# A causal attention layer with a mixture of experts: the second query chunk's key tiles taken in the order 0, 4, 1, 5, 2, 6, 3, 7 in place of 0 to 7

## The chip, the cores and the metric

The kernel runs on one core of a Trainium2 chip. The metric is the device time of one execution in microseconds (us). Five engines work side by side, each through its own list of instructions in order: TensorE (PE in the profile), VectorE (DVE), ScalarE (ACT), GpSimd (POOL) and SyncE (SP), which here only issues transfers. They wait for each other through semaphores.

## The reference

A batch of four sequences of 1024 tokens, 128 wide, goes through an attention layer with a small feed-forward part and then through a mixture of eight experts, each followed by a layer norm. What matters here is the attention, 16 heads of 8 dimensions:

```
q = l2_normalise(rms_norm(x) @ Wq); k = l2_normalise(rms_norm(x) @ Wk); v = rms_norm(x) @ Wv
attn = (q @ k.T + rel_bias[bucket(distance)]) * scale      # per head
attn = where(key before query, attn, -1e6)
attn = softmax(attn)
y = (attn @ v) @ Wo + x
```

The bucket of the relative position changes only over the first 112 distances; farther keys all have the last bucket. The mask is causal and strict.

## The kernel before, in words

The attention of one sequence is a list of 48 blocks, `BLOCKS`. A block is (g, qc, j): a quad of four heads g (0 to 3), a chunk of 512 queries qc (0 or 1) and a tile of 128 keys j. Chunk 0 sees key tiles 0 to 3, chunk 1 sees 0 to 7, so a quad is 12 blocks: positions 0 to 3 are chunk 0, positions 4 to 11 are chunk 1. In what follows "tile 3" is key tile j=3 of the second chunk, "quad 1" is g=1, and positions count inside a quad.

For the second chunk the tiles differ. Tiles 0, 1 and 2 are far from all its queries: their bias is constant, folded into the scores by extra rows. Tiles 3 to 7 are near: VectorE adds the bias and the mask to a strip of scores in PSUM, `near`, line 1287 (240 columns for each of four heads; 112 for tile 3) or line 1292 (tiles 6 and 7, two heads in one instruction). Tiles 5, 6 and 7 also lose the queries ahead of the keys: 384, 256 and 128 columns are left. Tiles 6 and 7 are packed, two heads in one PSUM bank, so they have two units of work where the others have four.

Per block four engines' programs do the following, each in the order of the list:

- TensorE: the four score matmuls of block i (line 620), then the probabilities times values of block i-1 ("PV", line 637), then whatever stage work the table `STAGES` gives to position i, then the scores of block i+1. Scores go to five PSUM banks in turn (`SCORE_SLOTS`), so the last of four scores waits until the third exponential of the block ahead has been taken.
- VectorE: the near adds of block i if it has any, then stage work of position i, then the near adds of block i+1.
- ScalarE: the exponentials of block i (line 905), each of which waits for its near add, or for the scores alone where the block is far; then stage copies of position i.
- GpSimd: only stage work.

Stage work is the rest of the layer: while sequence v is in attention, the projections and normalisation of sequence v+1 ("A" stages) and the output projection, feed-forward and routing of sequence v-1 ("C" stages) are spread over the 48 positions by hand:

```
    (16, "qkv", 7), (16, "h", 3), (16, "qk_n", 0), (16, "split", 0), (16, "split", 1), (16, "qk_square", 1),
    (28, "z", 5), (28, "qk_n", 1), (28, "z", 6), (28, "split", 5), (28, "z", 7),
    (40, "logits", 1), (40, "shift_logits", 0), (40, "route", 0),
    (41, "route", 1), (41, "route", 2),
```

The first number is the index of the block in the list: 16, 28 and 40 are position 4 of quads 1, 2 and 3, so they stand at the first block of the second chunk. The kernel's function `round_(v, a, b, c)` of each engine runs one sequence; round 0 has no C stages, but VectorE cuts the first sequence's queries and keys into bf16 parts there (`LATE_SPLITS`, blocks 3 to 13); rounds 1 and 2 have A and C stages; round 3 has no A stages. Four rounds of 48 blocks run from 53 us to 498 us of the profiled execution; the experts follow.

PV of a chunk adds up in one PSUM bank over its tiles: the first one listed clears it (j == 0), the last one closes it (j == 7). Semaphore counts go by position in the list.

Of the kernel before, what the change touches and what calls it, by code (L numbers as in the profile page):

```python
# [29 lines left out]
QUADS = HEADS // GROUP  # L30
PAIRS = HEADS // 2
CHUNK = 512
QCHUNKS = SEQ // CHUNK
CT = CHUNK // P
# [7 lines left out]
REPEATS = 16  # L42


BLOCKS = [(g, qc, j) for g in range(QUADS) for qc in range(QCHUNKS) for j in range(CT * (qc + 1))]
NBLK = len(BLOCKS)
NSTEP = GROUP * NBLK

# [6 lines left out]
def heads_of(qc, j):  # L55


    return [(0, 2), (1, 3)] if CHUNK - first_col(qc, j) <= CHUNK // 2 else [(h,) for h in range(GROUP)]


UNITS = [(i, hs) for i, (g, qc, j) in enumerate(BLOCKS) for hs in heads_of(qc, j)]
UNIT_OF = {(i, h): u for u, (i, hs) in enumerate(UNITS) for h in hs}
# [7 lines left out]
RD_COUNT = [sum(2 if m % QCHUNKS == 0 else 1 for m in range(n + 1)) for n in range(NCHUNK)]  # L70
LAST = [max(i for i in range(NBLK) if BLOCKS[i][0] * QCHUNKS + BLOCKS[i][1] == n) for n in range(NCHUNK)]
QUAD0 = [min(i for i in range(NBLK) if BLOCKS[i][0] == g) for g in range(QUADS)]


def near_cols(qc, j):

    lo = P * j - CHUNK * qc
    return max(lo, 0), min(lo + NEAR, CHUNK), max(-lo, 0)
# [6 lines left out]

IS_NEAR = [near_cols(*BLOCKS[i][1:])[0] < near_cols(*BLOCKS[i][1:])[1] for i, _ in UNITS]
NEAR_COUNT = np.cumsum(IS_NEAR).tolist()
# [122 lines left out]
QUAD_STEPS = 2 * SPLIT_STEPS  # L210
LATE_SPLITS = {i: [] for i in range(len(BLOCKS))}
for quad, blocks in ((1, (3, 4, 4, 5, 5)), (2, (5, 6, 7, 8, 9)), (3, (10, 11, 11, 12, 13))):
# [1458 lines left out]
```

## Time and profile before

| what | value |
|---|---|
| runs | 771.35 us median of 3 (771.3 to 775.82) |
| the profiled execution's own time | 774.6 us |
| its span, first to last instruction | 772.8 us |
| busy: PE, DVE, ACT, POOL | 659.5, 505.4, 480.7, 272.5 us |
| mean granted TensorE clock | 0.935 of full speed |

Times in the rows are microseconds from the span's start. A timeline row is one instruction or several alike in a run, with its start and the time to the end of the last; the bracket says how long the engine sat idle before it and what ended that. Busy shares are averages over stages with different limits; what bounds a place is read from the waits there.

### The profile page before, as it was taken

The page shows a single profiled execution, that of the slowest core. Times are in us where ns is not written, and L with a number is a line of the kernel's source. Part 1 is how long each engine was busy: PE and PEld are TensorE (multiplying, and loading weights), DVE is VectorE, ACT ScalarE, POOL GpSimd, SP SyncE. Part 2 cuts the span into 40 slices and gives each one's busy share as a digit, 9 for nine tenths or more (in the row PEclk, how much of TensorE's full clock was granted, in tenths as well). Part 3 has the DMA queues.
Part 4 walks back from the last instruction along what each step waited for, and adds up shares of the span by engine and source line. Part 5 has one row for each costly group of instructions (what it writes and reads, how often), then busy time and mean ns, then how long its engine had stood idle before and what let it go on. Part 6 is the DMA issues. An engine that isn't in the chain of part 4 may idle for free.

```text
span 772.8 us, 13909 instructions
## 1 busy us (share of the span) xinstructions
PE 659.5 (85%) x4813; PEld 354.8 (46%) x4813; DVE 505.4 (65%) x1370; ACT 480.7 (62%) x1112; POOL 272.5 (35%) x228
## 2 busy tenths in 40 slices
PE   3528878889999999998999998989998999899960
PEld 1302212223332433342433343356665999898950
DVE  3858897666998856989856467613432566868653
ACT  2118677788776878777868878641432665475651
POOL 3400120103303175203173004461470455676752
PEclk9759899999998999999989999999999999999995
DMA  7854401380002570001670000250011223342513
GB/s 199 100 105 83 83 1 28 50 142 1 2 1 28 107 135 8 2 7 23 110 137 1 1 1 2 71 204 1 1 53 43 62 71 95 93 133 71 148 39 109
DMA packets 108739, 49.21 MB, mean 64 GB/s; under 512 B 74660, under 2 KB 103886, under 8 KB 108654
## 3 DMA queue, kind: packets, MB, share of 16 engines
q1 hardware_dynamic: 104066, 39.16, 25.2%
q0 software_dynamic: 4352, 8.99, 3.4%
q8 instruction: 38, 0.62, 0.4%
q14 instruction: 31, 0.25, 0.1%
q10 hardware_dynamic: 252, 0.19, 0.1%
HBM read 20.06 MB, written 12.53 MB: 42 GB/s over the span
## 4 chain that ended last, share of the span: by engine, by line
PE 50%; DVE 23%; ACT 14%; DMA 5%; issue 5%; SPq 2%; POOL 1%; DVEq 0%; ACTq 0%
ACT probs L905 12%; PE ps L637 11%; PE ps L825 6%; PE ps L833 5%; PE ps L620 5%; PE ps L760 4%; PE ps L753 4%; PE ps L669 3%; DVE ps L1287 3%; PE ps L708 3%; PE ps L702 2%; DVE ps L1292 2%; DMA picked<-kt_mem,qt_mem 2%; PE ps L649 2%; DVE mem L1155 1%
## 5 line engine op out<-in xcount | busy, mean ns | idle before, releaser
L905 ACT ACTIVATE probs<-ps 128x512 f32<-128x512 f32 (+2 forms) x640 | 309.1, 572 | 114.8 <-DVE ps L1287 67.7
L637 PE MATMUL ps<-probs,v_one 128*9 128x512 f32 (+3 forms) x1536 | 169.1, 514 | 19.7 <-ACT probs L905 16.1
L620 PE MATMUL ps<-qt_mem,kt_mem 64*128 64x512 bf16 (+3 forms) x768 | 128.2, 341 | 33.3 <-DMA qt_mem<-mem 22.6
L1287 DVE TENSOR_TENSOR ps<-ps,mem 128x240 f32<-128x240 f32 (+1 forms) x320 | 100.1, 381 | 24.3 <-PE ps L620 23.4
L1107 POOL DMA_INDIRECT picked<-kt_mem,qt_mem x72 | 81.7, 1135 | 76.2 <-DVE kt_mem L1537 71.0
L620 PEld LDWEIGHTS ps<-qt_mem,kt_mem 64*128 64x128 bf16 x768 | 33.0, 94 | 152.5 <-ACT probs L905 96.0
L1063 POOL DMA_INDIRECT rows<-stage,idx x64 | 61.8, 966 | 67.6 <-DVE idx L1403 49.3
L1292 DVE TENSOR_TENSOR ps<-ps,mem 128x256 f32<-128x256 f32 (+1 forms) x128 | 63.7, 543 | 33.3 <-PE ps L620 32.9
L637 PEld LDWEIGHTS ps<-probs,v_one 128*9 128x9 f32 x1536 | 23.7, 89 | 76.0 <-ACT probs L905 50.1
L1537 DVE TENSOR_SCALAR kt_mem<-ps,qt_mem 128x128 f32<-128x128 f32 x72 | 25.2, 350 | 46.2 <-PE ps L833 45.9
L939 ACT ACTIVATE mem<-ps,kt_mem 128x128 f32<-128x128 f32 x144 | 40.7, 374 | 17.2 <-PE ps L825 17.2
L891 ACT ACTIVATE probs<-ps,s_b 128x512 f32<-128x512 f32 x32 | 22.0, 687 | 46.8 <-PE ps L753 46.8
L983 POOL TENSOR_TENSOR v_one<-qkv,ones_f 128x256 f32<-128x256 f32 x16 | 11.2, 705 | 89.7 <-PE ps L637 88.7
L1019 POOL TENSOR_TENSOR a_work<-qkv 128x1024 f32<-128x1024 f32 x8 | 18.3, 2288 | 61.8 <-ACT qkv L868 61.8
L825 PE MATMUL ps<-mem,kt_mem 128*128 128x128 f32 x288 | 38.6, 277 | 1.5 <-DVE mem L1532 1.4
L833 PE MATMUL ps<-kt_mem,mem 128*128 128x128 f32 x288 | 38.1, 276 | 0.6 <-ACT mem L939 0.6
L1042 POOL TENSOR_TENSOR y<-c_work 128x1024 f32<-128x1024 f32 x4 | 7.6, 1892 | 87.8 <-DVE c_work L1350 87.8
L669 PE MATMUL ps<-w_qkv,qk_n 128*128 128x384 f32 x64 | 32.9, 619 | 4.8 <-DVE o_tok L1313 4.0
L825 PEld LDWEIGHTS ps<-mem,kt_mem 128*128 128x128 f32 x288 | 35.0, 192 | 3.0 <-DVE kt_mem L1517 2.5
L708 PEld LDWEIGHTS ps<-w,h_t 128*128 128x128 f32 x256 | 30.1, 192 | 13.3 <-issue 8.4
L702 PE MATMUL ps<-c_t,w 128*128 128x512 f32 x64 | 33.8, 625 | 2.1 <-DVE y L1342 1.2
L760 PE MATMUL ps<-s_w,probs 128*128 128x128 f32 x256 | 32.1, 287 | 3.9 <-ACT probs L891 2.7
(211 smaller groups left out, 1069.9 us busy)
## 6 DMA issues: line engine op xcount, KB each, us to landing
qt_mem<-rows SPq DMA_DIRECT2D x72, 65.0 KB, 1.9
mem<-in_moe_w SPq DMA_DIRECT2D x2, 2048.0 KB, 13.1
xs<-in_x SPq DMA_DIRECT2D x4, 512.0 KB, 6.9
x_all<-picked SPq DMA_DIRECT2D x8, 256.0 KB, 3.1
out<-xs SPq DMA_DIRECT2D x8, 256.0 KB, 2.8
mem<-bias_line SPq DMA_DIRECT2D x8, 240.0 KB, 9.9
qkv<-picked SPq DMA_DIRECT2D x6, 256.0 KB, 3.4
picked<-kt_mem,qt_mem POOLq DMA_INDIRECT x72, 2.4
```

Source lines behind the costliest of these rows:

```text
L620: nc.tensor.matmul(ps[:, BANK_SCORES + unit % SCORE_SLOTS, cols], k_t[part, g, j // CT, at_k:at_k + P], q_t[part, g, qc, at_q + lo:at_q + ...
L637: mm = nc.tensor.matmul(ps[32 * h:32 * h + HD + 1, BANK_O, lo:CHUNK], v_one[:, 2 * g + h // 2, j, h % 2, :], probs[:, unit % PROB_SLOTS, a ...
L669: nc.tensor.matmul(bank[:, 0:3 * E], x_t[:, P * n:P * (n + 1)], w_qkv[:], start=True, stop=True).then_inc(a_full, 1)
L708: last = nc.tensor.matmul(tile_cols(bank, t), h_t[:, c, P * t:P * (t + 1)], w_2[:, c, :], start=(c == 0), stop=(c == FC - 1))
L760: last = nc.tensor.matmul(tile_cols(ps[:, BANK_O, :], t), sh_h[:, c, P * t:P * (t + 1)], s_w2[:, c, :], start=(c == 0), stop=(c == FC - 1))
L825: last = nc.tensor.matmul(ps[:, k % HBUF, SLOTS * c:SLOTS * (c + 1)], x_w[k % WBUF][:, P * c:P * (c + 1)], x_xt[:, k % XTBUF, :], start=Tr ...
L833: last = nc.tensor.matmul(ps[:, 4 + k % 2, 0:E], x_h[:, k % HBUF, c, :], x_w[k % WBUF][:, HIDDEN + E * c:HIDDEN + E * (c + 1)], start=(c = ...
L905: nc.scalar.activation(probs[:, slot, cols], ps[:, bank, cols], ACT.Exp).then_inc(exp_done, 1)
L1063: nc.gpsimd.indirect_dma_start(out=rows, out_offset=bass.IndirectOffsetOnAxis(ap=idx[:, k, t:t + 1], axis=0), in_=stage[:, k, t, 0:ROW], i ...
L1107: nc.gpsimd.indirect_dma_start(out=picked, out_offset=bass.IndirectOffsetOnAxis(ap=x_rows[:, k, E:E + 1].bitcast(U32), axis=0), in_=x_y[:, ...
L1287: nc.vector.tensor_tensor(bank, bank, bias_near[:, first, off:off + hi - lo], ALU.add).then_inc(near_added, 1)
L1292: nc.vector.tensor_tensor(both, both, bias_near[:, first:first + 3:2, off:off + hi - lo], ALU.add).then_inc(near_added, 1)
```

## The change

The order of the second chunk's key tiles becomes 0, 4, 1, 5, 2, 6, 3, 7; the first chunk keeps 0, 1, 2, 3. All tables are built from the list, so scores, near adds, exponentials and PV follow it, while stage work stays at its positions. No operation is added or removed.

```diff
-BLOCKS = [(g, qc, j) for g in range(QUADS) for qc in range(QCHUNKS) for j in range(CT * (qc + 1))]
+
+KEYS = [[j for first in range(CT) for j in range(first, CT * (qc + 1), CT)] for qc in range(QCHUNKS)]
+BLOCKS = [(g, qc, j) for g in range(QUADS) for qc in range(QCHUNKS) for j in KEYS[qc]]
```

Line numbers of the changed kernel are higher by two. On VectorE, at position 4 of quad 1 in round 1, the list before has the stage work (qk_n, split 0, split 1; then the normalising of the chunk before and qk_ss) ahead of the first near add of the second chunk, tile 3's of 112 columns:

```order
L1217 TENSOR_TENSOR qk_n<-qkv,qk_rs 128x1024
L1155 CAST mem<-qk_n 128x2x64x8
L1157 TENSOR_TENSOR qk_n<-qk_n,mem 128x1024
L1307 TENSOR_SCALAR o_rd<-ps 128x16
L1310 RECIPROCAL o_rd<-o_rd 128x16
L1313 TENSOR_TENSOR o_tok<-ps,o_rd 128x4x32
L1187 TENSOR_REDUCE qk_ss<-a_work 128x128
L1189 TENSOR_SCALAR qk_ss<-qk_ss 128x128
L1287 TENSOR_TENSOR ps<-ps,mem 128x112 x4
```

And the same place in the changed kernel, where tile 4's and tile 5's adds of 240 columns stand:

```order
L1219 TENSOR_TENSOR qk_n<-qkv,qk_rs 128x1024
L1157 CAST mem<-qk_n 128x2x64x8
L1159 TENSOR_TENSOR qk_n<-qk_n,mem 128x1024
L1289 TENSOR_TENSOR ps<-ps,mem 128x240 x4
L1309 TENSOR_SCALAR o_rd<-ps 128x16
L1312 RECIPROCAL o_rd<-o_rd 128x16
L1315 TENSOR_TENSOR o_tok<-ps,o_rd 128x4x32
L1189 TENSOR_REDUCE qk_ss<-a_work 128x128
L1191 TENSOR_SCALAR qk_ss<-qk_ss 128x128
L1289 TENSOR_TENSOR ps<-ps,mem 128x240 x4
```

Tile 4's add now stands right behind the three stage operations of position 4, where before VectorE met no add until position 7.

On VectorE in quad 2 of round 1 the list before has the feed-forward's sum (line 1342), its centring (1347 to 1350) and the normalising of the chunk before ahead of tile 3's add, and split 6 (1157) between tile 3's and tile 4's:

```order
L1217 TENSOR_TENSOR qk_n<-qkv,qk_rs 128x1024
L1155 CAST mem<-qk_n 128x2x64x8
L1342 SCALAR_TENSOR_TENSOR y<-ps,c_stat,c_work 128x128 x4
L1347 TENSOR_REDUCE c_stat<-y 128x8
L1348 TENSOR_SCALAR c_stat<-c_stat 128x8
L1307 TENSOR_SCALAR o_rd<-ps 128x16
L1310 RECIPROCAL o_rd<-o_rd 128x16
L1313 TENSOR_TENSOR o_tok<-ps,o_rd 128x4x32
L1350 TENSOR_TENSOR c_work<-y,c_stat 128x1024
L1287 TENSOR_TENSOR ps<-ps,mem 128x112 x4
L1157 TENSOR_TENSOR qk_n<-qk_n,mem 128x1024
L1287 TENSOR_TENSOR ps<-ps,mem 128x240 x4
```

The same place in the changed kernel:

```order
L1219 TENSOR_TENSOR qk_n<-qkv,qk_rs 128x1024
L1157 CAST mem<-qk_n 128x2x64x8
L1344 SCALAR_TENSOR_TENSOR y<-ps,c_stat,c_work 128x128 x4
L1289 TENSOR_TENSOR ps<-ps,mem 128x240 x4
L1349 TENSOR_REDUCE c_stat<-y 128x8
L1350 TENSOR_SCALAR c_stat<-c_stat 128x8
L1309 TENSOR_SCALAR o_rd<-ps 128x16
L1312 RECIPROCAL o_rd<-o_rd 128x16
L1315 TENSOR_TENSOR o_tok<-ps,o_rd 128x4x32
L1352 TENSOR_TENSOR c_work<-y,c_stat 128x1024
L1289 TENSOR_TENSOR ps<-ps,mem 128x240 x4
L1159 TENSOR_TENSOR qk_n<-qk_n,mem 128x1024
```

Tile 4's add stands behind the sum, ahead of the centring; tile 5's behind the centring.

On TensorE at the end of quad 2 of round 0, a place without stage work, scores (line 620) and PV (line 637) take turns; before, the columns left fall from block to block up to the next quad's scores of 512 columns:

```order
L620 MATMUL ps<-qt_mem,kt_mem 128x512 x4
L637 MATMUL ps<-probs,v_one 9x512 x4
L620 MATMUL ps<-qt_mem,kt_mem 128x384 x4
L637 MATMUL ps<-probs,v_one 9x512 x4
L620 MATMUL ps<-qt_mem,kt_mem 128x256 x4
L637 MATMUL ps<-probs,v_one 9x384 x4
L620 MATMUL ps<-qt_mem,kt_mem 128x128 x4
L637 MATMUL ps<-probs,v_one 9x256 x4
L620 MATMUL ps<-qt_mem,kt_mem 128x512 x4
```

The same place in the changed kernel, with line numbers 622 and 639:

```order
L622 MATMUL ps<-qt_mem,kt_mem 128x512 x4
L639 MATMUL ps<-probs,v_one 9x384 x4
L622 MATMUL ps<-qt_mem,kt_mem 128x256 x4
L639 MATMUL ps<-probs,v_one 9x512 x4
L622 MATMUL ps<-qt_mem,kt_mem 128x512 x4
L639 MATMUL ps<-probs,v_one 9x256 x4
L622 MATMUL ps<-qt_mem,kt_mem 128x128 x4
L639 MATMUL ps<-probs,v_one 9x512 x4
L622 MATMUL ps<-qt_mem,kt_mem 128x512 x4
```

PV of 512 columns (tile 3's) now stands between tile 7's scores and the next quad's, where PV of 256 columns (tile 6's) stood.

## Rows read from the trace of the kernel before

**Rows 1.** Waits: who waited for whom, us in total, times, longest.

```profile
ACT probs L905 <- DVE ps L1287: 67.7, 50, 25.8
...
ACT probs L905 <- DVE ps L1292: 32.6, 45, 2.8
```

**Rows 2.** Timeline of ACT, quad 1 of round 1, tiles 1, 3, 4, 5, 7: start, length.

```profile
203.34 2.12 ACT L905 ACTIVATE probs<-ps 128x512 f32<-128x512 f32 x4
...
210.55 2.06 ACT L905 ACTIVATE probs<-ps 128x512 f32<-128x512 f32 x4 [2.59 <-DVE ps L1287]
212.91 2.06 ACT L905 ACTIVATE probs<-ps 128x512 f32<-128x512 f32 x4 [0.30 <-DVE ps L1287]
216.39 1.64 ACT L905 ACTIVATE probs<-ps 128x384 f32<-128x384 f32 x4 [1.42 <-DVE ps L1287]
...
220.77 2.84 ACT L905 ACTIVATE probs<-ps 128x256 f32<-128x256 f32 x6 [0.17 <-PE ps L637]
```

**Rows 3.** Timeline of DVE, quad 1 of round 1, positions 4 to 8.

```profile
203.04 1.23 DVE L1217 TENSOR_TENSOR qk_n<-qkv,qk_rs 128x1024 f32<-128x1024 f32 x1 [0.73 <-ACT qkv L868]
204.30 2.27 DVE L1155 CAST mem<-qk_n 128x1024 bf16<-128x1024 f32 x1
206.60 1.52 DVE L1157 TENSOR_TENSOR qk_n<-qk_n,mem 128x1024 f32<-128x1024 f32 x1
...
210.24 0.82 DVE L1287 TENSOR_TENSOR ps<-ps,mem 128x112 f32<-128x112 f32 x4
...
212.46 1.36 DVE L1287 TENSOR_TENSOR ps<-ps,mem 128x240 f32<-128x240 f32 x4
213.73 0.68 DVE L1155 CAST mem<-qk_n 128x1024 bf16<-128x1024 f32 x1
```

**Rows 4.** Timeline of POOL, the same stretch.

```profile
203.08 2.93 POOL L1019 TENSOR_TENSOR a_work<-qkv 128x1024 f32<-128x1024 f32 x1 [7.46 <-ACT qkv L868]
```

**Rows 5.** Timeline of PE, the same stretch: a feed-forward stage between PV and scores.

```profile
213.64 1.16 PE L708 MATMUL ps<-w,h_t 128*128 128x128 f32 x8
```

**Rows 6.** Timeline of ACT, quad 2 of round 0, tile 2 to the next quad.

```profile
126.92 7.64 ACT L905 ACTIVATE probs<-ps 128x512 f32<-128x512 f32 x16 [0.17 <-PE ps L620]
135.18 1.16 ACT L905 ACTIVATE probs<-ps 128x512 f32<-128x512 f32 x2 [0.62 <-DVE ps L1292]
136.80 0.71 ACT L905 ACTIVATE probs<-ps 128x256 f32<-128x256 f32 x2 [0.46 <-DVE ps L1292]
137.82 3.60 ACT L905 ACTIVATE probs<-ps 128x512 f32<-128x512 f32 x8 [0.30 <-DVE ps L1287]
```

**Rows 7.** Timeline of PE, the same stretch: PV of 512 and of 256 columns.

```profile
131.00 1.05 PE L637 MATMUL ps<-probs,v_one 128*9 128x512 f32 x8
...
136.40 0.62 PE L637 MATMUL ps<-probs,v_one 128*9 128x256 f32 x8 [0.73 <-ACT probs L905]
```

**Rows 8.** Timeline of DVE, quad 2 of round 1.

```profile
233.31 1.13 DVE L1342 SCALAR_TENSOR_TENSOR y<-ps,c_stat,c_work 128x128 f32<-128x128 f32 x4
...
238.49 2.41 DVE L1157 TENSOR_TENSOR qk_n<-qk_n,mem 128x1024 f32<-128x1024 f32 x1
...
242.21 1.21 DVE L1353 TENSOR_REDUCE c_stat<-y 128x8 f32<-128x1024 f32 x1
```

**Rows 9.** Timeline of ACT, quad 2 of round 1: tiles 1 and 2, next quad.

```profile
233.56 4.17 ACT L905 ACTIVATE probs<-ps 128x512 f32<-128x512 f32 x8 [1.73 <-PE ps L620]
...
249.96 2.06 ACT L905 ACTIVATE probs<-ps 128x512 f32<-128x512 f32 x4 [0.87 <-DVE ps L1287]
```

**Rows 10.** Timeline of DVE, quad 3 of round 1: the last instruction of route 0.

```profile
261.14 0.22 DVE L1378 TENSOR_TENSOR hit<-pr,lg_s 128x64 f32<-128x64 f32 x1
```

**Rows 11.** Timeline of ACT, quad 3 of round 1: tiles 1 and 2.

```profile
259.93 4.00 ACT L905 ACTIVATE probs<-ps 128x512 f32<-128x512 f32 x8
```

**Rows 12.** Timeline of PE: PV of tile 4, quad 2 of round 1.

```profile
243.50 1.90 PE L637 MATMUL ps<-probs,v_one 128*9 128x512 f32 x8
```

**Rows 13.** Windows: busy us of each engine (instructions), granted clock, DMA share, GB/s.

```profile
242.60:249.40 6.80, 6.66 (x38) 0.91 (x38) 5.16 (x13) 4.37 (x10) 5.54 (x3) 0.50 0.00 0
```

## The prediction

> **What bounds the kernel now.** I read the waits first, then the timelines of ScalarE and VectorE block by block, because the change only permutes blocks and busy shares cannot tell what a permutation does. In the attention rounds the exponentials want to run back to back: where nothing disturbs them, three blocks of 512 columns and one of 384 take 7.64 us together [rows 6], so 2.0 us and 1.64 us each. Where they wait, they mostly wait for a near add: 67.7 us for the one form, of which 25.8 is one wait ahead of the attention, and 32.6 us for the packed form [rows 1]. So the question is when VectorE reaches each near add, and when TensorE reaches the scores ahead of it.
>
> Two paths lead to the exponentials of block i+1. One is ScalarE itself: the end of block i. The other is: end of the exponentials of block i-1, PV of i-1, TensorE's stage work of position i, scores of i+1, and, if i+1 is near, its add. With PV of 512 columns at 1.05 us and of 256 at 0.62 [rows 7], this second path takes some 1.5 us to a far block and 1.9 to a near one, in the clear; it hides behind a block of 2.0 us and not behind tiles 5, 6 and 7, whose exponentials take 1.64, 1.16 and 0.71 [rows 2, 6]. Of VectorE's list, a near add of block i+1 stands behind all stage work of position i. Before, positions 4, 5 and 6 are far, so VectorE meets no add until position 7: three blocks, over 6 us, in which stage work costs nothing. Quad 1 of round 1 shows it: three stage operations begin at 203.04, the last begins at 206.60 and takes 1.52, and tile 3's add comes at 210.24 [rows 3]; tile 1's exponentials go at 203.34 regardless, and the wait for VectorE shows only ahead of tile 3, 2.59 us, and of tile 5, 1.42 [rows 2].
>
> **The change, part by part.** No instruction is added or removed; busy time per engine stays. Three things move.
>
> First, tile 4 at position 5. Its add stands behind the stage work of position 4, so VectorE has one block to hide it, not three. In quad 1 of round 1 that work ends at 206.60 + 1.52 = 208.12. The add's first head lets the first exponential go 0.45 us later (a quarter of the 1.36 us for four [rows 3], and the hand-over; 0.31 for tile 3, 210.24 to 210.55). So tile 4 begins at 208.57 where tile 1 began at 203.34 [rows 2, 3]: 5.2 us lost at once. TensorE, in order, stands in the scores of position 6 meanwhile, with the feed-forward matmuls of position 6 queued behind.
>
> Second, what is repaid. Tiles 4 and 1 run back to back, 208.57 to about 212.65. Tile 5, at position 7: PV of tile 4 (1.05) and the feed-forward stage (1.16 [rows 5]) lie ahead of its scores, so scores at 212.75, add 213.15, exponentials 213.6 to 215.25; VectorE is free in time, the old 2.59 us wait is gone. Tile 2: stage work again, 215.8 to 217.85. Tile 6: PV of tile 5, a stage, then the feed-forward's sum on VectorE (1.13, as in [rows 8]) ahead of the add: 219.75 to 220.9. Tile 3: a copy of ScalarE's own, 221.4 to 223.45. Tile 7: waits for the stage matmul of position 10 and for a second copy, 224.0 to 224.7. Next quad: 225.3, where before tile 7 began at 220.77 and the next quad directly behind its 0.71, at about 221.5 [rows 2]. That is 3.8 us more; back-to-back blocks overlap by some 0.1, so I take 3.7.
>
> Third, the seam. Before, tile 6 (1.16) and tile 7 (0.71) come last and the waits ahead of 6, 7 and the next quad are 0.62, 0.46 and 0.30 where no stage work disturbs [rows 6], 1.4 together. After, tile 3 stands between 6 and 7. The wait ahead of 6 goes (tile 2 hides it); tile 3 waits behind tile 6, because PV of tile 2 (1.05) and then scores and add need about 1.8 against 1.16: 0.6; the next quad waits behind tile 7, because tile 3's PV is 1.05 where tile 6's was 0.62 [rows 7]: path 1.9 against 0.7, 1.2. Together 1.8, so 0.4 worse for each of fifteen quads, 6 us of the sum; it is in the quad terms here.
>
> The other quads by the same two-path walk. Quad 2 of round 1: the feed-forward's sum begins at 233.31 and takes 1.13 [rows 8]; tile 4's add starts at 234.4, its exponentials at 234.85 where tile 1 began at 233.56 [rows 9]; the centring behind it delays tile 5's add to 239.1 and its start to 239.55; split 6 (2.41) and the variance (1.21 and small ones [rows 8]) hold tile 6's add to 244.5. From there tile 6 ends at 246.4, tiles 3 and 7 follow at once, and the next quad begins at 250.0, back-to-back overlaps taken off. Before it began at 249.96 [rows 9], but in a stretch of slow clock (below) in which PV took 0.85 longer [rows 7, 12] and a shorter PV about 0.5; without that it is 248.6. I let both orders lose the same to the clock: 1.4. Quad 3: route 0 ends at 261.14 + 0.22 [rows 10], tile 4 begins at 261.75 where tile 1 began at 259.93 [rows 11]: 1.8 lost, 0.8 repaid ahead of tiles 5 and 3, 0.45 at the seam: 1.45. Quad 0: only the chunk's evacuation (0.69) stands there: 0.2. Round 2 repeats round 1. Round 0 has no feed-forward work, but the first splits: quads 0 to 3 give 1.0, 1.6, 1.7 and 0.6. Round 3 has no qk_n and splits, so quad 1 falls to 0.6; quad 2 stays, 1.6; quad 3, 0.35, as no quad follows; quad 0, 0.5. Sums: quad 0 1.9, quad 1 9.6, quad 2 6.1, quad 3 3.9: 21.5 us. The profiled execution took 774.6, so it would take 796.1; against the median of 771.35 shown, 793.
>
> Hidden at nothing: GpSimd's and SyncE's waits count blocks and quads, whose ends move with the rest; the transposes of the next sequence land a round ahead. The cover is a whole quad (tile 1 begins at 203.34 in quad 1 and at 233.56 in quad 2 [rows 2, 9], 30 us), so 4 us of delay do not reach its end; without it each quad would wait for its transposes. The order of VectorE's list shows that the change does what it says.
>
> What of quad 1's stall is the operation and what a collision? The cast took 2.27 us at 204.30, while GpSimd's square ran from 203.08 for 2.93 [rows 3, 4], and 0.68 at 213.73 [rows 3]. The Trainium skill's SBUF — State Buffer, in SBUF: two separate sides, says the port pair that VectorE and GpSimd share is an exclusive lock held for a whole instruction. By that rule the collision stays, as square and cast wait for the same copy in both orders, and quad 1 keeps its 3.7; without it quad 1 would lose 1.6 less in each of rounds 0 to 2, 788 in all. The row bears out the rule; I keep it.
>
> **Bounds.** The walk shifts everything behind a delay; if later waits for GpSimd's results absorb half, 21.5 becomes about 11: 782. Upward it is the clock, below.
>
> **The rivals.** *Slower still: the clock falls in the new stalls.* Between 242.6 and 249.4 the granted clock is 0.50, the 1.2 GHz level, after TensorE had stood waiting for exponentials; PV of tile 4 took 1.90 there, not 1.05 [rows 7, 12, 13]. A stall of 5 us ahead of tile 4 may bring such a stretch each time: two PVs and a feed-forward stage on the path, 0.85, 0.85 and about 1, less what the stretches of before give back: 1.5 to 2 for each of some six stalls (quads 1 and 2 of rounds 0 to 2), 10 us: 803. The Trainium skill's TensorE: Matmul & The Clock Gate, in What's actually happening, says that the default state is throttled and activity releases it; the row agrees.
>
> *Not slower: the waits only change places.* If VectorE's early delay in each quad equals what it lost later (2.59 and 1.42 in quad 1), only the seam or nothing stays: 771 to 777, say 774. Against it: tile 4's delay is 5.2 against 4.3 of waits that go in quad 1, and TensorE's stages behind it wait too.
>
> *Faster: near adds hide behind far blocks.* Every second block is far, so VectorE has 4 us between two adds of tiles 4, 5 and 6. If stage work of position 4 ended within the 2.0 us of tile 0's exponentials, nothing would be lost ahead of tile 4, and the waits of 2.59 and 1.42 would go: 4 in quad 1 of three rounds, a third of that in each of their quads 2 and 3, 20 in all less the seam's 6: 14 us, 757. The point that decides is whether that work is done about 2 us into tile 0's exponentials; in quad 1 it is done 5 us later.
>
> **How the numbers follow.** The forecast, 793, has a chance of 0.6; the clock's 803, 0.2; places only, 774, 0.13; faster, 757, 0.07. 1% is 8 us, about what a measurement here can tell from no change; so slower 0.8, same 0.13, faster 0.07. The range goes from the absorbed half, a little wider, to the clock's case with 2 more: 780 to 805; it leaves out the last two cases.
>
> **What would show it.** In the changed profile ScalarE should wait about 5 us for VectorE ahead of tile 4 in quad 1 of rounds 0, 1 and 2, and about 1.3 and 1.8 in quads 2 and 3; no wait over 1 us ahead of tile 5 in quad 1; the total of waits for the plain near add above 85 us, from 67.7; a wait of about 1.2 ahead of each quad's first block, from 0.3; engines' busy times as before, but for a longer PE where the clock is low. Quad 1 of round 1 should take some 4 us more than its like. I am wrong if tile 4 starts on time in quad 1, or if the delays there vanish before the quad ends.

## The result and the profile after

The changed kernel takes 798.07 us (median of 4 runs, 797.43 to 800.84) against 773.03 for the kernel before beside it (4 runs, 771.3 to 775.82): 3.3% slower, a ratio of 1.0334 [1.0306, 1.0363]. Forecast were 793 and a range of 780 to 805. Its profiled execution spans 795.6 us, before 772.8; busy times hardly moved (PE 659.4, DVE 507.8, ACT 478.6, POOL 273.0 us), and the mean granted clock is 0.94. So the span's 23 us are waits.

The waits of the changed kernel, in the columns of [rows 1]; line numbers are higher by two:

```profile
ACT probs L907 <- DVE ps L1289: 92.9, 48, 25.5
...
ACT probs L907 <- DVE ps L1294: 36.2, 43, 2.8
```

The plain near add cost 67.7 us before and 92.9 now: 25 us more, as much as the whole change (the packed form adds 3.6, and waits for TensorE shrink). Where? Timelines of quad 1 in round 1 answer to [rows 2 to 5]: first VectorE, then ScalarE from tile 4 on, then TensorE behind the stall, then GpSimd.

```profile
207.62 1.22 DVE L1219 TENSOR_TENSOR qk_n<-qkv,qk_rs 128x1024 f32<-128x1024 f32 x1 [0.73 <-ACT qkv L870]
208.88 2.27 DVE L1157 CAST mem<-qk_n 128x1024 bf16<-128x1024 f32 x1
211.18 1.52 DVE L1159 TENSOR_TENSOR qk_n<-qk_n,mem 128x1024 f32<-128x1024 f32 x1
212.73 1.36 DVE L1289 TENSOR_TENSOR ps<-ps,mem 128x240 f32<-128x240 f32 x4
...
219.56 1.36 DVE L1289 TENSOR_TENSOR ps<-ps,mem 128x240 f32<-128x240 f32 x4 [3.40 <-PE ps L622]
```

```profile
213.18 4.03 ACT L907 ACTIVATE probs<-ps 128x512 f32<-128x512 f32 x8 [5.10 <-DVE ps L1289]
220.00 1.64 ACT L907 ACTIVATE probs<-ps 128x384 f32<-128x384 f32 x4 [2.79 <-DVE ps L1289]
222.10 2.06 ACT L907 ACTIVATE probs<-ps 128x512 f32<-128x512 f32 x4 [0.46 <-PE ps L622]
225.98 1.16 ACT L907 ACTIVATE probs<-ps 128x512 f32<-128x512 f32 x2 [1.81 <-DVE ps L1294]
...
231.50 2.06 ACT L907 ACTIVATE probs<-ps 128x512 f32<-128x512 f32 x4 [0.86 <-DVE ps L1289]
```

```profile
213.84 1.58 PE L622 MATMUL ps<-qt_mem,kt_mem 64*128 64x512 bf16 x3 [3.39 <-ACT probs L907]
215.35 1.89 PE L639 MATMUL ps<-probs,v_one 128*9 128x512 f32 x8
217.18 2.08 PE L710 MATMUL ps<-w,h_t 128*128 128x128 f32 x8
```

```profile
207.67 2.93 POOL L1021 TENSOR_TENSOR a_work<-qkv 128x1024 f32<-128x1024 f32 x1 [7.45 <-ACT qkv L870]
210.56 1.06 POOL L985 TENSOR_TENSOR v_one<-qkv,ones_f 128x256 f32<-128x256 f32 x1
```

Read them in order. VectorE's three stage operations end at 212.70 and tile 4's add follows at once; ScalarE, which had nothing else, waited 5.10 us for it and then took tiles 4 and 1 back to back (x8). The next wait, 2.79 ahead of tile 5, names VectorE, but VectorE itself waited 3.40 for TensorE's scores. And TensorE was slow: PV of tile 4 took 1.89 and the feed-forward stage 2.08, where [rows 7] have 1.05 and [rows 5] 1.16. The clock says why (columns as in [rows 13], the granted clock behind POOL's):

```profile
207.00:212.40 5.40, 3.44 (x26) 1.69 (x25) 4.71 (x3) 1.08 (x3) 3.95 (x2) 1.00 0.01 2
212.40:219.20 6.80, 5.36 (x21) 2.23 (x23) 3.62 (x10) 4.03 (x8) 0.00 (x0) 0.50 0.00 0
219.20:226.00 6.80, 6.80 (x55) 2.91 (x54) 5.03 (x16) 3.72 (x9) 0.00 (x0) 1.00 0.00 0
```

TensorE stood for 3.39 us, up to 213.84, waiting for tile 4's exponentials. Within that wait, at 212.4, its granted clock fell to 0.50, the 1.2 GHz level, and it stayed there up to 219.2. Round 2 shows the same at 335.2 to 342.1.

Quad by quad, the time from the start of tile 0's exponentials to the next quad's, after minus before, in us, worked out from the timelines of ScalarE (the last quad, which has no next, up to the end of its last PV):

| second chunk of | round 0 | round 1 | round 2 | round 3 | sum | forecast |
|---|---|---|---|---|---|---|
| quad 0 | 1.68 | 0.09 | 0.09 | 0.42 | 2.3 | 1.9 |
| quad 1 | 3.29 | 5.37 | 5.40 | 0.29 | 14.4 | 9.6 |
| quad 2 | 1.96 | -0.56 | 0.08 | 1.77 | 3.3 | 6.1 |
| quad 3 | 0.57 | 2.96 | 2.94 | 2.27 | 8.7 | 3.9 |

The sums add up to 28.6; the first chunks take 3.0 less and what lies outside the attention 2.8 less, which makes the span's 22.8. The 3.0 arise in round 0. The trace of the kernel before has 20.9 us at 0.50 there and the changed kernel's 14.8, and a later run, with the old order in quads 0 to 2, takes 3.8 less in the same chunks, so the 3.0 belong to the trace of before and not to the change. That the forecast's 21.5 lies close to the span's 22.8 is therefore partly luck: the quads lost 7.1 more than it said, and 5.8 that it did not have came off elsewhere.

### The profile page after: what moved, and what is told of

It is laid out like the page before. It is cut to its first block, busy times and chain, and to the rows that moved or that the text cites. A ratio compares the mean times of both kernels' runs of the same rounds, so it can differ in the third digit from the quotient of the medians.

```text
span 795.6 us, 13910 instructions
## 1 busy us (share of the span) xinstructions
PE 659.4 (83%) x4813; PEld 353.1 (44%) x4813; DVE 507.8 (64%) x1370; ACT 478.6 (60%) x1112; POOL 273.0 (34%) x228
## 4 chain that ended last, share of the span: by engine, by line
PE 51%; DVE 20%; ACT 16%; issue 5%; DMA 4%; SPq 2%; POOL 1%; DVEq 0%; ACTq 0%
ACT probs L907 13%; PE ps L639 12%; PE ps L622 6%; PE ps L827 6%; PE ps L835 5%; PE ps L710 4%; PE ps L762 4%; PE ps L755 3%; DVE ps L1289 3%; DVE ps L1294 2%; PE ps L671 2%; DMA picked<-kt_mem,qt_mem 2%; PE ps L704 2%; PE ps L651 1%; DVE mem L1157 1%
## 5 line engine op out<-in xcount | busy, mean ns | idle before, releaser
L907 ACT ACTIVATE probs<-ps 128x512 f32<-128x512 f32 (+2 forms) x640 | 307.5, 577 | 141.3 <-DVE ps L1289 92.9
L622 PE MATMUL ps<-qt_mem,kt_mem 64*128 64x512 bf16 (+3 forms) x768 | 130.9, 341 | 43.6 <-DMA qt_mem<-mem 22.4
L1044 POOL TENSOR_TENSOR y<-c_work 128x1024 f32<-128x1024 f32 x4 | 7.6, 1893 | 92.9 <-DVE c_work L1352 92.9
L710 PEld LDWEIGHTS ps<-w,h_t 128*128 128x128 f32 x256 | 31.7, 200 | 14.4 <-issue 9.4
L710 PE MATMUL ps<-w,h_t 128*128 128x128 f32 x256 | 35.4, 291 | 1.4 <-ACT h_t L884 1.4
```

The lines of the kernel that those rows point to most:

```text
L622: nc.tensor.matmul(ps[:, BANK_SCORES + unit % SCORE_SLOTS, cols], k_t[part, g, j // CT, at_k:at_k + P], q_t[part, g, qc, at_q + lo:at_q + ...
L710: last = nc.tensor.matmul(tile_cols(bank, t), h_t[:, c, P * t:P * (t + 1)], w_2[:, c, :], start=(c == 0), stop=(c == FC - 1))
L907: nc.scalar.activation(probs[:, slot, cols], ps[:, bank, cols], ACT.Exp).then_inc(exp_done, 1)
```

## The experiments

**Which half of the order costs.** The new order does two things: it brings tiles 4 and 5 forward, and it puts tile 3 between 6 and 7. Each alone, the front in the first new line and the tail in the second:

```diff
-KEYS = [[j for first in range(CT) for j in range(first, CT * (qc + 1), CT)] for qc in range(QCHUNKS)]
+KEYS = [[0, 1, 2, 3], [0, 4, 1, 5, 2, 3, 6, 7]]
+KEYS = [[0, 1, 2, 3], [0, 1, 2, 4, 5, 6, 3, 7]]
```

> Second chunk's tiles in the order 0, 4, 1, 5, 2, 3, 6, 7: the turns of far and near at the front as in the change, the narrow packed tiles 6 and 7 last as before. Stage theory (VectorE's stage work of position 4 holds up tile 4, TensorE's stages and a slow clock behind it make it worse; the seam at the quad's end is 0.4 us per quad): 25 less the seam's 6, so 19 us over the kernel before, about 792. Tail theory (the loss comes from tile 3 with its wide PV standing between 6 and 7): no loss is left, 773 within 3.

> Order 0, 1, 2, 4, 5, 6, 3, 7: three far tiles first as before, tile 3 between 6 and 7 as in the change. Stage theory: the seam alone, 0.4 us for each of fifteen quads, 779, with 776 to 784 allowed for the stage work that now meets wider adds. Tail theory: the whole loss, 798.

The front alone took 796.67 us, 1.0301 [1.0259, 1.0342]; the tail alone 788.31, 1.0192 [1.0136, 1.0247]. Each missed its number upward, and 23 and 15 make more than the whole 25: they don't add up, and why not was not followed further. The front has quad 1's loss whole (5.07 and 5.56 in rounds 1 and 2, where the whole change has 5.37 and 5.40). The tail alone costs 0.55 in quad 0 and 0.75 in quad 1 of rounds 1 and 2, near the 0.4 of the seam, but 2.4 in quad 3 of round 1. There ScalarE reaches the next quad's first block after 3.83 us, and TensorE shows what stood ahead of it:

```profile
282.61 2.06 ACT L907 ACTIVATE probs<-ps 128x512 f32<-128x512 f32 x4 [3.83 <-DVE ps L1289]
```

```profile
277.63 1.90 PE L639 MATMUL ps<-probs,v_one 128*9 128x512 f32 x8 [0.45 <-ACT probs L907]
279.45 2.07 PE L747 MATMUL ps<-e_b,h_t 9*128 9x128 f32 x8
281.46 1.04 PE L622 MATMUL ps<-qt_mem,kt_mem 64*128 64x512 bf16 x4
```

PV of tile 3, 512 columns, and a C stage (L747) lie between tile 7's exponentials and the next scores, both at half clock (0.50 from 277.7 to 284.5). Most of the 2.4 is that clock. In round 2 the same place ran at the full clock, and quad 3 lost 0.62. PV, the stage and ScalarE's wait there:

```profile
396.84 1.05 PE L639 MATMUL ps<-probs,v_one 128*9 128x512 f32 x8 [0.45 <-ACT probs L907]
397.82 1.15 PE L747 MATMUL ps<-e_b,h_t 9*128 9x128 f32 x8
```

```profile
400.06 3.60 ACT L907 ACTIVATE probs<-ps 128x512 f32<-128x512 f32 x8 [2.07 <-DVE ps L1289]
```

Behind the front, the tail adds only 1.4 us to the time (798.07 against 796.67), which the runs don't tell from nothing: the ratios' intervals overlap.

**Is it the stage work ahead of tile 4's add?** The changed kernel with three stages of quad 1 moved behind that add (the first number is the block):

```diff
-    (16, "qkv", 7), (16, "h", 3), (16, "qk_n", 0), (16, "split", 0), (16, "split", 1), (16, "qk_square", 1),
-    (17, "z", 0),
+    (16, "qkv", 7), (16, "h", 3), (16, "qk_square", 1),
+    (17, "z", 0), (17, "qk_n", 0), (17, "split", 0),
-    (19, "qk_rs", 3), (19, "z", 2),
+    (19, "split", 1), (19, "qk_rs", 3), (19, "z", 2),
```

> The changed order, and in quad 1 the three stage operations of VectorE moved from position 4: qk_n 0 and split 0 to position 5 (behind tile 4's add, ahead of a far tile), split 1 to position 7. Stage theory: tile 4 of quad 1 starts on time, and tile 5 waits about 1.8 us in its place; some 4 us back in each of rounds 0, 1 and 2, and 1 to 2 more where the clock no longer falls: 782 to 787. If the order of far and near by itself is what costs, the time stays within 3 us of 798.

784.71 us, 1.0133 [1.0093, 1.0173], as the stage theory said; tile 5 of quad 1 waits 1.69 in round 1, for the 1.8 expected. On VectorE tile 4's add now waits for its scores, not the other way round:

```profile
207.24 1.36 DVE L1289 TENSOR_TENSOR ps<-ps,mem 128x240 f32<-128x240 f32 x4 [0.60 <-PE ps L622]
208.51 1.89 DVE L1219 TENSOR_TENSOR qk_n<-qkv,qk_rs 128x1024 f32<-128x1024 f32 x1
```

Quad 1's change fell from 3.29, 5.37 and 5.40 in rounds 0 to 2 to 1.00, -0.35 and -0.34: in rounds 1 and 2 the order by itself costs nothing there. Over the four rounds quad 1 lost 13.8 less, and the time is 13.4 less than the changed kernel's. The low clock behind tile 4 is gone from rounds 1 and 2 as well, so this run gives the stall and the clock behind it together.

**How much of it is the collision with GpSimd?** The changed kernel, with GpSimd's square, and the operation of GpSimd behind it (`v_one`), held until tile 4's adds are done:

```diff
                         pool.wait_ge(qk_ss_ready, 2 * bb + 1)
+                        if later(bb):
+                            pool.sem_inc(waited, 1)
+                            pool.wait_ge(near_added, NNEAR * (bb - 1) + NEAR_COUNT[UNITS_TO[16] + GROUP - 1])
```

> The changed kernel, but GpSimd's square of the second half of queries and keys waits for tile 4's four near adds in quad 1, so that it no longer runs beside VectorE's cast and subtraction. If the collision of these is what makes the cast take 2.27 us and not 0.68, tile 4's add comes 1.6 to 1.9 us earlier, its wait in quad 1 falls from 5.1 to about 3.4, quad 1's loss in rounds 0 to 2 from 3.3, 5.4 and 5.4 to about 1.7, 3.7 and 3.7, and the time from 798 to about 793 (789 if the slow clock behind the stall goes too). If the cast is slow for a reason of its own, the time stays at 798.

793.87 us, 1.0244 [1.0202, 1.0286]: 4.2 less than the changed kernel. Quad 1 shows 8.5 less over the rounds, but in the profiled execution quad 2 and the first chunks lost 2.9 more than in the changed kernel's, and 3.2 went outside the attention. VectorE, then GpSimd, in round 1:

```profile
208.24 0.69 DVE L1160 CAST mem<-qk_n 128x1024 bf16<-128x1024 f32 x1
208.97 1.22 DVE L1162 TENSOR_TENSOR qk_n<-qk_n,mem 128x1024 f32<-128x1024 f32 x1
210.23 1.36 DVE L1292 TENSOR_TENSOR ps<-ps,mem 128x240 f32<-128x240 f32 x4
```

```profile
211.67 1.89 POOL L1024 TENSOR_TENSOR a_work<-qkv 128x1024 f32<-128x1024 f32 x1 [12.10 <-DVE ps L1292]
213.52 0.61 POOL L985 TENSOR_TENSOR v_one<-qkv,ones_f 128x256 f32<-128x256 f32 x1
```

The cast took 0.69, not 2.27, and the square it had run beside 1.89, not 2.93; the subtraction took 1.22, not 1.52, and `v_one`, which it had run beside, 0.61, not 1.06. Tile 4's wait fell from 5.10 to 3.24. The collision is 1.86 of it (forecast 1.6). This run also separates the clock, by chance. TensorE behind tile 4 in round 1, and then in round 2:

```profile
212.80 1.30 PE L639 MATMUL ps<-probs,v_one 128*9 128x512 f32 x8
214.03 2.08 PE L710 MATMUL ps<-w,h_t 128*128 128x128 f32 x8
...
334.43 1.05 PE L639 MATMUL ps<-probs,v_one 128*9 128x512 f32 x8
335.41 1.16 PE L710 MATMUL ps<-w,h_t 128*128 128x128 f32 x8
```

In round 1 the clock fell (213.5 to 216.9), in round 2 it did not, though TensorE had stood for the same 1.53 us ahead of both; quad 1 lost 3.20 and 1.69. So quad 1's 5.4 is 1.7 of plain delay, 1.9 of collision and, as what is left, some 1.8 of clock. PV and the stage on the path took 0.84 and 0.92 longer in the changed kernel, which is as much.

**Can a busy TensorE keep the clock?** The changed kernel with dummy matmuls on TensorE in quad 1 of rounds 1 and 2, in three sizes: 11 behind the first feed-forward stage; the same and 12 between tile 1's scores; the same and 7 there. The stage's dummies:

```diff
+                    if n == 0 and bb < 2:
+                        for _ in range(11):
+                            nc.tensor.matmul(tile_cols(ps[:, c_of(bb, name, half), :], CT - 1), h_t[:, 0, 0:P],
+                                             w_2[:, 0, :], start=True, stop=True)
```

> The changed kernel with eleven more matmuls (3 us, results overwritten) on TensorE at position 5 of quad 1 in rounds 1 and 2, where it stands waiting for tile 4's exponentials. Clock as a part of the loss: the granted clock stays at 1 behind the stall, PV of tile 4 takes 1.05 us in place of 1.89 and the stage behind it 1.16 in place of 2.08, about 1.8 us back per round, 794.5. If TensorE's clock is off the path there: 798 within 1. If the extra matmuls are themselves in the way: above 799.

> The changed kernel with dummy matmuls on TensorE in quad 1 of rounds 1 and 2: 11 behind the first feed-forward stage, as in the run ahead of this, and 12 more between the four score matmuls of tile 1, which wait for tile 4's exponentials. If a busy TensorE keeps the full clock, PV of tile 4 takes 1.05 and the stage behind it 1.16 (not 1.9 and 2.1), quad 1's loss falls from 5.4 to about 3.7 in both rounds, and the time is about 795. If the clock falls all the same, 798 to 800; if the dummies stand in the way, above 800.

> As the run with 23 dummy matmuls, but only 7, not 12, between tile 1's scores, so that these end with tile 4's exponentials and PV of tile 4 is not held up. If the slow clock behind quad 1's stall costs 1.5 us or more, as rounds 1 and 2 of the run with the square moved differ by (3.20 and 1.69), PV takes 1.05 and the stage 1.16, quad 1's loss falls from 5.4 to 3.5 to 3.9 in rounds 1 and 2, and the time from 798 to about 795. If the time behind the stall is set by something else than the clock, quad 1's loss stays at 5.3 with PV at 1.05.

With 11 the clock fell all the same, only later and for half as long (215.6 to 219.0): quad 1 lost 5.12 and 5.07, the time was 800.27, 1.0356 [1.0311, 1.0401]. With 12 more it stayed full, but PV of tile 4 came 1.7 us later, behind the dummies: 5.29 and 5.30, 800.79 us, 1.0372 [1.0331, 1.0414]; that run says nothing on the price. With 7 more it stayed full and PV was held up by 0.6 us only. The clock and TensorE of the last, round 1:

```profile
212.00:219.00 7.00, 7.00 (x50) 4.75 (x49) 5.43 (x11) 4.03 (x8) 1.06 (x2) 1.00 0.00 0
```

```profile
217.38 1.04 PE L643 MATMUL ps<-probs,v_one 128*9 128x512 f32 x8
218.35 1.16 PE L714 MATMUL ps<-w,h_t 128*128 128x128 f32 x8
```

Quad 1 lost 4.18 in both rounds, 1.2 less than the changed kernel, and with the 0.6 of delay that is the 1.8. The time did not follow: 798.37 us, 1.0354 [1.0321, 1.0386], where 795 was expected. In its profiled execution the attention is only 1.7 us shorter than in the changed kernel's, and the span 0.5. Some low clock came elsewhere instead (378.5 to 382.0, in quad 2 of round 2, which lost 0.9 more); why the median shows none of it is open.

**Is quad 3's loss its own?** The order of before, the new one in quad 3 alone:

```diff
-BLOCKS = [(g, qc, j) for g in range(QUADS) for qc in range(QCHUNKS) for j in KEYS[qc]]
+BLOCKS = [(g, qc, j) for g in range(QUADS) for qc in range(QCHUNKS)
+          for j in (KEYS[qc] if g == 3 else range(CT * (qc + 1)))]
```

> The order of before in quads 0 to 2, the new order in quad 3 alone. If quad 3's loss arises there (routing work on VectorE ahead of tile 4's and 5's adds, the ranking matmuls ahead of tile 2's scores, the seam), all of its 8.7 us come: about 782 us, against 773 before; the prediction's own term for quad 3 would give 777. If quad 3 loses only because the quads ahead of it push work and slow clock into it, 773 to 775.

776.26 us, 1.0036 [1.0017, 1.0055]: a little over the 773 to 775 expected had it lost nothing by itself, 0.7 under the 777 of the prediction's own term, and 6 under the 782 of the whole loss. In the trace quad 3 lost 0.57, 1.93, 1.95 and 1.49, that is 5.9 of its own, between the forecast's 3.9 and the 8.7. What is missing are 1.0 in rounds 1 and 2 and 0.8 in round 3; in rounds 1 and 2 of the changed kernel PV of tile 1 there took 1.86 and 1.90 at half clock, here 1.05. The span of the profiled execution grew by only 1.1: over the attention rounds it has 20 us at 0.50, that of before 41, and its first chunks of round 0 alone take 3.8 less. Whether the same lies behind the 3.3 by which the median grew, where quad 3 lost 5.9, is not shown. ScalarE in round 1 of this run, from tile 4 on:

```profile
259.09 4.03 ACT L908 ACTIVATE probs<-ps 128x512 f32<-128x512 f32 x8 [1.82 <-DVE ps L1290]
263.82 1.64 ACT L908 ACTIVATE probs<-ps 128x384 f32<-128x384 f32 x4 [0.71 <-DVE ps L1290]
266.12 2.06 ACT L908 ACTIVATE probs<-ps 128x512 f32<-128x512 f32 x4 [0.66 <-PE ps L623]
...
276.43 2.06 ACT L908 ACTIVATE probs<-ps 128x512 f32<-128x512 f32 x4 [2.04 <-DVE ps L1290]
```

1.82 ahead of tile 4 is the routing on VectorE, as forecast. The 2.04 ahead of the next quad, from 1.21 before, is the seam with a C stage of 1.15 on TensorE in it.

**A version that beats both.** If stage work ahead of a near add is the cost, the order of before can gain by moving some. Three tries on the kernel before; the lines of quad 1 are the same in all:

```diff
-    (16, "qkv", 7), (16, "h", 3), (16, "qk_n", 0), (16, "split", 0), (16, "split", 1), (16, "qk_square", 1),
+    (16, "qkv", 7), (16, "h", 3), (16, "qk_n", 0), (16, "split", 0), (16, "qk_square", 1),
-    (20, "v", 0), (20, "split", 2), (20, "z", 3),
+    (20, "v", 0), (20, "split", 1), (20, "z", 3),
-    (22, "qk_rs", 4), (22, "h", 5),
+    (22, "split", 2), (22, "qk_rs", 4), (22, "h", 5),
```

The first also moves split 6 from block 31 to 35 and split 7 from 34 to 36. The second has the lines of quad 1 alone. The third adds this, and the variance goes from block 32 to 33:

```diff
                     pool.wait_ge(centred, bb + 1)
+                    if bb + 1 in (1, 2):
+                        pool.sem_inc(waited, 1)
+                        pool.wait_ge(near_added, NNEAR * (bb + 1) + NEAR_COUNT[UNITS_TO[31]])
```

> The order of before, with five VectorE stages moved: split 1 from position 4 to 8 of quad 1, split 2 from 8 to 10, split 6 and split 7 from positions 7 and 10 of quad 2 to its end and to the start of quad 3. If stage work ahead of a near add is what the exponentials wait for, the waits of 2.59 us ahead of tile 3 and 1.24 ahead of tile 4 go in rounds 0 to 2, 1.2 us of quad 1 and 1.0 of quad 2 are gained in each, and the time falls from 773 by 6 to about 767. If the waits only move to the next tiles, it stays within 2 us of 773.

> The order of before, with two VectorE stages of quad 1 moved alone: split 1 from position 4 to 8, split 2 from 8 to 10; quad 2 as before. In the run with five stages moved, quad 1 gained 0.8, 1.2 and 1.2 us in rounds 0 to 2, and the start of quad 3 lost what quad 2 gained, as split 6 took 2.65 us there beside GpSimd. If that is so, these 3.2 us stay: 769.7 against 773, a ratio of 0.996. If quad 1's gain is given back in the next quads, 773.

> The run with quad 1's two stages moved, and in quad 2 of rounds 1 and 2 GpSimd's square of the centred sum waits for tile 4's first near add, so that it no longer runs beside split 6, and the variance on VectorE goes from position 8 to 9. If the collision is what makes split 6 take 2.41 us, it takes about 1.2, tile 4's wait of 1.24 goes, and 1 us more is gained in each of two rounds: about 767.5, a ratio of 0.993. If the variance, 1.5 us later, then holds up tile 6 or the later steps, 769 to 771.

The first gave nothing: 772.9 us, 0.9991 [0.9974, 1.0008]. Quad 1 gained its 0.8, 1.2 and 1.2, but in rounds 1 and 2 the start of quad 3 lost 2.7 and 1.3. VectorE and GpSimd there:

```profile
243.58 2.65 DVE L1156 TENSOR_TENSOR qk_n<-qk_n,mem 128x1024 f32<-128x1024 f32 x1
```

```profile
241.29 1.90 POOL L1047 TENSOR_TENSOR stage<-c_work,c_stat 128x1024 f32<-128x1024 f32 x1
243.26 1.89 POOL L982 TENSOR_TENSOR stage<-stage,ones_f 128x1024 f32<-128x1024 f32 x1
```

Split 6 now ran beside the second of these and took 2.65, and ScalarE waited 2.63 us ahead of quad 3's first block. The clock took part here too: TensorE stood for 1.94 us, and the clock was at 0.50 from 248.0 to 254.8 in round 1 and from 364.0 to 367.4 in round 2, with the larger loss behind the longer stretch. PV of 512 columns took 1.89 in the first. No run separates the two. With quad 1's moves alone the gain stays: 768.53 us, 0.9938 [0.9916, 0.996]. With the collision in quad 2 removed too, 766.96 us, 0.9932 [0.9909, 0.9955]; split 6 of that run takes 1.21 and tile 4 follows tile 3 without a wait (x12):

```profile
233.28 1.21 DVE L1160 TENSOR_TENSOR qk_n<-qk_n,mem 128x1024 f32<-128x1024 f32 x1
```

```profile
232.86 5.72 ACT L905 ACTIVATE probs<-ps 128x512 f32<-128x512 f32 x12 [0.35 <-DVE ps L1290]
239.89 1.16 ACT L905 ACTIVATE probs<-ps 128x512 f32<-128x512 f32 x2 [1.32 <-DVE ps L1295]
```

Both beat the kernel before; from each other they are not told apart by the times.

## Why the prediction was right, and where its terms were not

- *Tile 4 is late by 5.2 in quad 1.* Right: from tile 0's start to tile 4's it is 8.11 us, to tile 1's before 2.85. The waits ahead of tile 4 are 5.10 in quad 1 and 1.82 in quad 3. In quad 2 the wait is 2.96, but tile 1 waited 1.73 there before, so the delay is 1.2, as forecast.
- *The repayment, to 3.7.* This term was mis-sized: quad 1 lost 5.4 in rounds 1 and 2. From tile 5 to the next quad the walk said 11.7, and the trace has 11.50; from tile 4 to tile 5 it said 5.0, and the trace has 6.82. "No wait over 1 us ahead of tile 5" is refuted by 2.79, and the 1.8 is the clock, which the term left out: in the run with the square moved, round 2, with the clock full, that wait is 0.98.
- *The collision stays.* Right: the cast is 2.27 again, and the run with the square moved removes it. The rule of the Trainium skill (SBUF — State Buffer, SBUF: two separate sides), an exclusive lock of the ports shared by VectorE and GpSimd, agrees with the pairs shown: 0.69 alone against 2.27, 1.21 against 2.41 and 2.65. The cast of 2.27 ended at 211.15, 0.55 us behind the end of the square at 210.60, as if it had stood until then.
- *Round 0.* Quad 1 lost 3.3 there, not 1.6, and 0.72 with the square moved. Of the 2.6 between, 1.86 is the collision, as in the other rounds (tile 4's wait fell from 5.59 to 3.73). The rest goes with the low clock behind tile 4, 6.8 us long in the changed kernel (103.1 to 110.0) and 3.4 with the square moved (104.2 to 107.6); no run separates it.
- *Quad 2, "I let both orders lose the same to the clock".* This failed. The prediction has the low clock of [rows 13] come after TensorE had stood waiting; the trace has no wait of TensorE over 0.53 us just ahead of it. That low clock is gone from quad 2 in rounds 1 and 2, and quad 2 changed by -0.56 and 0.08, not by 1.4 each. Rounds 0 and 3, without it, gave 1.96 and 1.77 for 1.7 and 1.6.
- *Quad 3 and the seam.* The forecast took the seam where no stage work stands. With the changed order a next quad's first block begins 1.21 us behind tile 7 on average, as said (before, 0.55, not 0.3), but 2.04 at the end of quad 3 in rounds 1 and 2, where a stage of 1.15 is added to PV of 512 columns. That and the low clock raise the forecast's 3.9 to 8.7.
- *The rivals.* The clock's fall came, at about the price given (1.8 for 1.5 to 2), but in quad 1, and not in quad 2, from which it went; over the attention rounds the traces have 41 us at 0.50 before and 46 after. So it mostly moved loss from one place to another and did not add 10 us. "Places only" is refuted by the waits' total, 92.9. "Faster" needed stage work that ends within tile 0's 2.0 us; where nothing stands there (quad 0 of rounds 1 and 2), the front alone gives 0.19 back, and with the stages moved quad 1 gives back 0.35. The old order with two stages moved gives 1.2 there, so no run shows a gain of the new order over the old one at its best.

## What to carry to other kernels

With in-order engines a block's place in the list is worth what stage work stands right ahead of the operation it waits for: before reordering blocks, list for each engine what is queued ahead of the first dependent one, and move stage work rather than blocks. A stall on the critical path can have a second price behind it, when TensorE comes back from it at the lower clock (some 1.8 us here, behind a wait of 5.1). Where VectorE and GpSimd both run long operations out of SBUF, holding the less urgent of them back can shorten both (4 us here, from 207.67 to 211.67).

## What the runs showed of the hardware

Beside one another, VectorE's cast and GpSimd's square both take longer than alone, 2.27 for 0.69 and 2.93 for 1.89, and so do the subtraction and `v_one` behind them, 1.52 for 1.22 and 1.06 for 0.61; the order in which they are issued decided 4 us of this kernel (798.07 against 793.87). And the clock fell within a stall of 3.39 us in which TensorE stood, and did not where matmuls filled the stall (7.00 busy of 7.00 us, clock 1.00). The Trainium skill's TensorE: Matmul & The Clock Gate, in What's actually happening, says that activity releases the throttle; this run agrees. Standing is not all that brings the fall, though. Two stalls of 1.53 us had a fall behind one and none behind the other. And in the kernel before the clock fell at 276.7 behind a stretch in which TensorE was busy (columns as in [rows 13]):

```profile
272.00:276.70 4.70, 4.51 (x48) 2.47 (x48) 3.10 (x6) 2.54 (x6) 3.76 (x4) 1.00 0.83 168
276.70:280.10 3.40, 3.32 (x20) 1.22 (x24) 3.39 (x10) 2.86 (x7) 2.51 (x3) 0.50 1.06 202
```

What brings it there is open. That 11 dummies only delayed the fall by 3 us, and that a kept clock did not show in the median, had not been expected.
